# Readerless matmuls, unsplit scores of two head groups, and four key tiles weighed in one step

## The diff under test

It sets matmuls whose result nobody reads ("warm") on TensorE, 14 ahead of step 0 and 3 in each step before step 24 that has no other odd work. The scores of the first two head groups are made from unsplit float32 rows: 16 rows of a slot in place of 48, copied straight from the rotated q and k (half0) into the slots by both queues. The four key tiles of a head group are weighed in the last of its four steps instead of one, one and two. Beside that the first loads and splits come in smaller parts, the loads of the first three feed-forward weights are issued later, splits of later ones go from GpSimd to VectorE, block 0 has three banks for its output projection and transposes in place of one, and some work within a step changes places on ScalarE and VectorE. The diff, cut to its core:

```diff
+WHOLE = 2
+MOVES = 8
+WARM_FIRST, WARM_STEP = 14, 3
...
-RAW_STEP = (3, 6, 9) + tuple(FFN_AT + (4 * j - 6) // 3 for j in range(NRING, SLOTS))
+RAW_STEP = (7, 12, 17) + tuple(FFN_AT + (4 * j - 6) // 3 for j in range(NRING, SLOTS))
...
+        half0 = sb("half0", [P, 2, TB])
...
-        def first_group_high(eng, r):
+        def move_whole(eng, g, r):
             for j in range(2):
-                at = HALF * (r + 2 * j)
-                lo = SLOT * r
-                q, k = qk_hi[at:at + HALF].bitcast(F32), qk_hi[64 + at:64 + at + HALF].bitcast(F32)
-                eng.dma_start(qk_s[0][lo:lo + 16, 0, j].bitcast(F32), q).then_inc(qk_in[0], 16)
-                eng.dma_start(qk_s[0][lo + 16:lo + 32, 0, j].bitcast(F32), q).then_inc(qk_in[0], 16)
...
+                at, lo = HALF * (GH * g + r + 2 * j), SLOT * r
+                for qk in range(2):
+                    eng.dma_start(qk_s[g][lo:lo + HD, qk, j].bitcast(F32),
+                                  half0[64 * qk + at:64 * qk + at + HALF]).then_inc(qk_in[g], 16)
+
+        def misc_bank(kind, b, n):
+            if b == 0 and n == 1 and kind in "PN":
+                return ps_ffn[0 if kind == "P" else 1]
+            return ps_misc
...
-            sp.wait_ge(qk_high, 1)
-            first_group_high(sp, 0)
-            sp.wait_ge(qk_low, 1)
-            first_group_low(sp, 0)
+            sp.wait_ge(rope_sum, rotated(0, 0))
+            move_whole(sp, 0, 0)
             sp.wait_ge(first_done, 6)
             sp.dma_start(xT_raw[:], xT[1]).then_inc(xT_in, 16)
-            store_high(0, 0)
-            store_low(0, 0)
-            load_qk(0, 1)
+            for r in range(2):
+                move_whole(sp, 1, r)
             store_high(0, 1)
             store_low(0, 1)
...
+                        rows = slice(lo, lo + (HD if g < WHOLE else PARTS))
+                        q, k = src[rows, 0, j, i * P:(i + 1) * P], src[rows, 1, j, k0:k0 + 2 * P]
+                        if g < WHOLE:
+                            q, k = q.bitcast(F32), k.bitcast(F32)
+                        mm = pe.matmul(ps_score[r][:, j * 2 * P:(j + 1) * 2 * P], q, k, start=True, stop=True)
...
                 i = s % NT
-                if i == 0:
+                if i < NT - 1:
                     return
                 pe.wait_ge(mask_done, T + 1)
-                weigh(b, s // NT, i - 1)
-                if i == NT - 1:
-                    weigh(b, s // NT, i)
+                for j in range(NT):
+                    weigh(b, s // NT, j)
...
-            warm(zeros[:, 0:P], zeros[:, 4 * P:8 * P], 6)
-            pe.wait_ge(xT_ready, 1)
+            warm(ps_ffn[2], zeros[:, 0:P], zeros[:, 4 * P:8 * P], 3)
...
+            warm(ps_score[0], wq_hi[:, 0, 0:P], wq_hi[:, 1, 0:TB], WARM_FIRST)
+            pe.wait_ge(rope_read, 4)
             for T in range(STEP_END):
...
+                if T < FFN_AT and not late and not misc_uses(T, True):
+                    warm(ps_ffn[2], wq_hi[:, 0, 0:P], wq_hi[:, 1, 0:TB], WARM_STEP)
...
-            qk_top(0, 0)
-            act.wait_ge(qk_high, 1)
-            first_group_high(act, 1)
-            act.wait_ge(qk_low, 1)
-            first_group_low(act, 1)
+            act.wait_ge(rope_sum, rotated(0, 0))
+            move_whole(act, 0, 1)
             qk_top(0, 1)
...
+                for j in range(NRING, SLOTS):
+                    if T == RAW_STEP[j] + 1:
+                        weight_bottom(j)
```

More of the change, by code:

```diff
@@ L334, in build @@
         ps_half = (ps_tile[QK - 1], ps_y[0][0])
-        N_CONST = 11
+        N_CONST = 9
         const_in, const_set, zero_set = sem("const_in"), sem("const_set"), sem("zero_set")
+        turns_in, x0_in, x0_hi, x0_split = sem("turns_in"), [sem("x00_in"), sem("x01_in")], sem("x0_hi"), sem("x0_split")
         wattn_in = [sem("wq0_in"), sem("wq1_in"), sem("wo_in")]
@@ L386, in qk_count, with halves_made, rotated @@
         def qk_count(g):
-            return 64 * (g // NQK + 1) + (20 * 16 if g % NQK == 0 else 0)
-        def first_group_high(eng, r):
-            for j in range(2):
-                at = HALF * (r + 2 * j)
-                lo = SLOT * r
-                q, k = qk_hi[at:at + HALF].bitcast(F32), qk_hi[64 + at:64 + at + HALF].bitcast(F32)
-                eng.dma_start(qk_s[0][lo:lo + 16, 0, j].bitcast(F32), q).then_inc(qk_in[0], 16)
-                eng.dma_start(qk_s[0][lo + 16:lo + 32, 0, j].bitcast(F32), q).then_inc(qk_in[0], 16)
[L398 to L408, removed]
+            return 64 * (g // NQK + 1) + (16 * MOVES - 64 if g % NQK < WHOLE else 0)
+        def halves_made(b, hf):
+            return 2 * b + hf
+        def rotated(b, hf):
+            return 2 * b + hf + 1
+        def move_whole(eng, g, r):
+            for j in range(2):
+                at, lo = HALF * (GH * g + r + 2 * j), SLOT * r
[6 more added lines that the diff above has]
+            return ps_misc
         block = ctx.enter_context(nc.Block())
@@ L415, in _ @@
             sp.dma_start(wq_f[:, 0], wqkv[:, 0]).then_inc(wattn_in[0], 16)
-            sp.dma_start(xT_raw[:], xT[0]).then_inc(xT_in, 16)
+            for kc in range(KD):
+                sp.dma_start(xT_raw[:, kc], xT[0][:, kc]).then_inc(x0_in[kc], 16)
             sp.dma_start(wq_f[:, 1], wqkv[:, 1]).then_inc(wattn_in[1], 16)
-            for dst, src in ((cos_s, cos), (sin_s, sin), (bias_s, bias), (lower_f, lower), (upper_f, upper),
+            for dst, src in ((cos_s, cos), (sin_s, sin)):
+                sp.dma_start(dst[:], src).then_inc(turns_in, 16)
+            for dst, src in ((bias_s, bias), (lower_f, lower), (upper_f, upper),
                              (ident_s, ident), (s1_s, s1), (s2_s, s2), (sh1_s, sh1), (sh2_s, sh2), (s3_s, s3.broadcast_to([P, D]))):
@@ L425, in store_high @@
             def store_high(b, hf):
-                n = 2 * b + hf
-                sp.wait_ge(qk_high, n + 1)
-                src = half1_hi if n == 1 else qk_hi
+                sp.wait_ge(qk_high, halves_made(b, hf))
+                src = half1_hi if b == 0 else qk_hi
                 if b > 0:
@@ L432, in store_high @@
                         sp.wait_ge(qk_in[g % NQK], qk_count(g))
-                lo = 32 if n == 0 else 0
-                for rows, parts in ((slice(lo, 64), slice(0, 2)), (slice(64 + lo, 128), slice(0, 3, 2))):
+                for rows, parts in ((slice(0, 64), slice(0, 2)), (slice(64, 128), slice(0, 3, 2))):
                     sp.dma_start(rows_d[hf][rows, parts],
-                                 src[rows].bitcast(F32).unsqueeze(1).broadcast_to([64 - lo, 2, 2, TB])
+                                 src[rows].bitcast(F32).unsqueeze(1).broadcast_to([64, 2, 2, TB])
                                  ).then_inc(qk_out, 16)
             def store_low(b, hf):
-                sp.wait_ge(qk_low, 2 * b + hf + 1)
-                src, lo = half1_lo if b == 0 and hf == 1 else qk_lo, 32 if b == 0 and hf == 0 else 0
-                for rows, part in ((slice(lo, 64), 2), (slice(64 + lo, 128), 1)):
+                sp.wait_ge(qk_low, halves_made(b, hf))
+                src = half1_lo if b == 0 else qk_lo
+                for rows, part in ((slice(0, 64), 2), (slice(64, 128), 1)):
                     sp.dma_start(rows_d[hf][rows, part], src[rows].bitcast(F32)).then_inc(qk_out, 16)
@@ L448, in load_qk @@
                 g, hf = 4 * b + hg, hg // 2
-                sp.wait_ge(qk_out, QK_STORES * (2 * b + hf + 1))
+                sp.wait_ge(qk_out, QK_STORES * halves_made(b, hf))
                 wait_count(sp, score_done, 8 * (g - 2))
@@ L557, in load_s @@
                     sp.wait_ge(rope_read, 4 * NB)
-                    sp.wait_ge(qk_low, 2 * NB)
+                    sp.wait_ge(qk_low, halves_made(NB - 1, 1))
                 sp.dma_start(wa[m][:], wh2[m]).then_inc(wa_in[m], 16)
@@ L582, in _ @@
             for T in range(STEP_END):
+                for hf in range(2):
+                    b = att_block(T, QK_B[hf] + 3)
+                    if b is not None and b > 0:
+                        store_high(b, hf)
+                        store_low(b, hf)
                 for j in range(SLOTS):
@@ L596, in _ @@
                     load_qk(0, 2)
[L597 to L603, removed]
                 for hg in range(NG):
@@ L698, in project_v, with project_out @@
                 return mm
-            def project_out(pair):
+            def project_out(acc, pair):
                 for u in range(2):
@@ L717, in misc_free @@
                 kind, b, n = MISC[no - 1]
+                if b == 0 and n == 1 and kind in "PN":
+                    n = 0
                 if kind in "AB":
@@ L729, in misc @@
                 no = MISC_NO[kind, b, n]
-                misc_free(no)
+                acc = misc_bank(kind, b, n)
+                if acc is ps_misc:
+                    misc_free(no)
                 if kind in "AB":
-                    pe.wait_ge(xT_ready, b + 1)
+                    pe.wait_ge(xT_ready, b)
                     for kc in range(KD):
```

(130 more changed lines are left out.)

36 lines of the change are left out of this document (7 added, 29 removed).

## What the kernel has to compute

```python
q, k, v = split(x @ Wqkv)                      # 16 heads of 16
q, k = apply_rope(q, k)
allowed = (dist <= 0) & (dist >= -(w - 1))     # w = 128, dist = key - query
weights = softmax(where(allowed, q @ k.T / sqrt(16), -inf))
x = layernorm(x + (weights @ v) @ Wout)
h = silu(x @ w1.T * w1_s) * (x @ w2.T * w2_s)  # 256 -> 1024, twice
h = gelu(h @ h1.T * h1_s)                      # 1024 -> 1024
h = gelu(h @ h2.T * h2_s)                      # 1024 -> 1024
out = layernorm(x + h @ w3.T * w3_s)           # 1024 -> 256
```

## Baseline

| | before |
|---|---|
| median of 3 runs | 1311.42 us (1309.05 to 1312.45) |
| the profiled execution's own time | 1305.13 us |
| its span in the profile | 1303.3 us |
| TensorE matmul busy | 1247.2 us, 96 % |
| VectorE, ScalarE, GpSimd busy | 801.5, 646.5, 535.3 us |
| mean granted TensorE clock | 0.973 of full speed |

### One profiled run, no edit

How to read it: one execution, slowest core, us unless ns; L and a number is a source line. 1 busy time by engine, 2 the same in 40 slices (tenths; PEclk the granted TensorE clock), 3 DMA queues, 4 the chain that set the end, 5 groups by cost and what they waited for, 6 DMA issues and landing times.

```text
span 1303.3 us, 21529 instructions
## 1 busy us (share of the span) xinstructions
PE 1247.2 (96%) x7140; PEld 988.3 (76%) x7140; DVE 801.5 (61%) x1498; ACT 646.5 (50%) x1857; POOL 535.3 (41%) x549
## 2 busy tenths in 40 slices
PE   5678999999999999999999999999999999999997
PEld 3445768777777777777777777788888888888886
DVE  5778745764765774775684672417767557557554
ACT  3665654643554564455364462247484373364332
POOL 2553765442452353353254571228734204204201
PEclk8768999999999999999999999999999999999999
DMA  5874599588578579579669977788895674674521
GB/s 142 249 204 97 158 304 314 186 254 272 192 209 296 192 205 307 173 208 300 214 183 311 316 281 250 282 290 309 280 407 169 207 275 157 205 272 159 178 97 49
DMA packets 111134, 298.32 MB, mean 229 GB/s; under 512 B 13552, under 2 KB 22384, under 8 KB 110896
## 3 DMA queue, kind: packets, MB, share of 16 engines
q1 hardware_dynamic: 110736, 296.55, 69.4%
q10 hardware_dynamic: 288, 0.39, 0.1%
HBM read 206.72 MB, written 81.00 MB: 221 GB/s over the span
## 4 chain that ended last, share of the span: by engine, by line
PE 88%; DMA 3%; POOL 3%; SPq 2%; ACT 2%; DVE 1%; issue 1%; ACTq 0%; DVEq 0%; POOLq 0%
PE bank L852 39%; PE bank L985 23%; PE bank L919 7%; PE bank L776 5%; PE bank L789 4%; PE bank L762 4%; PE bank L687 3%; PE bank L707 2%; PE bank L696 1%; POOL ring_lo L1604 1%; DMA ring_raw<-in_wffn 1%; DMA qk_d<-qk_lo 1%; PE bank L746 1%; DMA xT_raw<-in_xT 1%; ACT prob L1038 1%
## 5 line engine op out<-in xcount | busy, mean ns | idle before, releaser
L985 PE MATMUL bank<-op_hi,wc 128*128 128x512 f32 x880 | 281.4, 390 | 0.0
L1631 POOL TENSOR_TENSOR prob<-prob,inv 128x512 f32<-128x512 f32 x128 | 133.0, 1041 | 193.6 <-DVE inv L1299 193.6
L852 PE MATMUL bank<-h_hi,ring_hi 128*128 128x512 f32 x512 | 207.1, 405 | 3.3 <-POOL ring_lo L1604 2.9
L852 PE MATMUL bank<-h_hi,ring_lo 128*128 128x512 f32 x512 | 201.2, 393 | 0.0
L852 PE MATMUL bank<-h_lo,ring_hi 128*128 128x512 f32 x512 | 199.9, 390 | 0.0
L1038 ACT ACTIVATE prob<-merged_s,low 128x128 f32<-128x128 f32 x512 | 198.4, 398 | 0.2 <-DVE low L1279 0.2
L985 PEld LDWEIGHTS bank<-op_hi,wc 128*128 128x128 f32 x880 | 165.5, 188 | 33.4
L1028 ACT ACTIVATE merged_s<-bank 128x256 f32<-128x256 f32 x192 | 63.1, 381 | 253.5 <-PE bank L762 253.3
L985 PE MATMUL bank<-op_lo,wc 128*128 128x512 f32 x440 | 171.9, 391 | 0.0
L1275 DVE COPY_PREDICATED merged_s<-take_s,bank 128x256 f32<-128x256 uint8 x192 | 74.0, 439 | 89.8 <-ACT merged_s L1028 88.5
L1371 DVE TENSOR_TENSOR op_lo<-r,op_hi 128x512 fp32r<-128x512 f32 x112 | 96.7, 868 | 50.1 <-ACT op_hi L1117 49.9
(11 more groups left out here) (135 smaller groups left out, 2487.1 us busy)
## 6 DMA issues: line engine op xcount, KB each, us to landing
ring_hi<-w_hi_d SPq DMA_DIRECT2D x84, 512.0 KB, 5.3
ring_lo<-w_lo_d SPq DMA_DIRECT2D x84, 512.0 KB, 6.5
wc<-wc_d SPq DMA_DIRECT2D x84, 512.0 KB, 3.6
qk_s<-qk_d SPq DMA_DIRECT2D x124, 192.0 KB, 4.9
h_d<-h_s SPq DMA_DIRECT2D x64, 256.0 KB, 5.7
r<-h_d SPq DMA_DIRECT2D x64, 256.0 KB, 5.7
qk_d<-qk_hi SPq DMA_DIRECT2D x28, 512.0 KB, 6.6
wc_d<-wc SPq DMA_DIRECT2D x28, 512.0 KB, 5.3
```

Of the source, the lines that this page charges most:

```text
L852: mm = pe.matmul(acc[:, :], w, a, start=(first and n == 0), stop=(last and n == 2))
L985: mm = pe.matmul(ps_tile[m][:, :], wt, a, start=(o in OPENS and kk == 0 and n == 0), stop=(kk == QK - 1 and n == 2), skip_group_check=True)
L1631: pool.tensor_tensor(p[:], p[:], inv[T % 2][:].unsqueeze(2).broadcast_to([P, GH, P]), ALU.mult).then_inc(prob_ready, 1)
```

## Measured

Run time went down by 0.83%.

The changed kernel takes 1299.67 us (median of 7 runs, 1296.68 to 1303.58) against 1309.95 us of the kernel before in the same runs (1306.99 to 1312.45): a ratio of 0.9917 with a 95 % interval of 0.990 to 0.9934. It is faster by 10.3 us, where 1284 us, 26 us less than before, was forecast; the time lies 0.7 us above the upper end of the range. The profiled execution of the kernel before (1305.13 us) was quicker than all its timed ones, that of the changed kernel (1299.93 us) was a usual one, so the two spans, 1303.3 and 1298.1 us, are only 5.2 us apart.

A forecast was written before the change was run, and what follows sets the result against it. Up to about 126 us queues, VectorE and GpSimd were taken to bound, then TensorE to the end of attention. 1311 us less 16 (start) and 11 (weighing) gave 1284 us, range 1268 to 1299.

The forecast's parts named there:

- the start of the kernel: Start, up to about 126 us: removed waits and a faster pace of the steps were to save 16 us in sum.
- the weighing: Full stretch: weighing four key tiles in one batch saves 0.26 to 0.70 us a group, 7 to 18 us, taken as 11.
- only TensorE's own time counts: From about 126 us to the end of attention: TensorE is full, so work on other engines was given no cost.
- The earlier first step: Start: the first group's copies fall from twelve issues on one queue to four, so step 0 comes about 7 us earlier.
- The second wait: Start: TensorE's 4.8 us wait for the next group's slot, read as the second group's; 4 us to be saved.
- the pace of the steps: Start: the steps were to run faster by 5 us, bounded from below by VectorE, 77 % of it work.
- hidden behind VectorE: Start: three warm matmuls of about 0.23 us in a free step and four-pass scores in eight steps, taken to cost nothing.
- a clock nearer to 1: Start: the added TensorE work was to bring the granted clock, 0.67 to 0.77 before, nearer to 1; no gain priced.
- The parts that were to stay: End of the kernel: the last 540 us were to stay as they were.

## Afterwards

### Why the forecast was too low

The forecast was 1284 us, 16 us from the start of the kernel and 11 us from the weighing, with everything else at no cost. Measured were 1299.67 us.

**The main cause of the gap is a line of the diff that the sum left out.** In the step loop of ScalarE the change moves the exponentials of a step ahead of the copy of v out of its PSUM bank. In the next step the output projection of the earlier block wants that bank. In the kernel before, the copy was done only 0.1 us after TensorE came to the bank, so it had no time to spare; in the changed kernel 1.64 us of exponentials stand ahead of the copy, and TensorE waits 2.2 us in most blocks, 13.0 us in six waits over the trace. (0.57 us of such a wait comes with the batch, which takes the weighing out of the step that filled this time before.) With the copy of v put first again and nothing else changed, the kernel took 1286.3 us, 13.4 us less; with the order of the change put into the kernel before, that kernel took 1321.0 us, 10.7 us more. The forecast said of the time from the start of the feed-forward part to the end of attention that only TensorE's own time counts there. That is the step that failed. It described the kernel before, in which TensorE was idle for 0.1 us of the 96 us from 376 us on, and it made every move on the other engines look free. But a full engine is full only as long as each other engine delivers ahead of it: a move that makes a delivery later by more than its slack becomes a wait at once.

**The measured outcome itself**, 10.3 us faster, is what that order leaves of the rest: a kernel with all of the change but that order is 23.4 us faster than the one before (1286.3 against 1309.7 us), and the order takes 13.4 us of it back. That 1286.3 us lies only 2.3 us from the forecast is in part luck: the readerless matmuls, a gain of 7.4 us without a price in the sum, stand against gains that were put too high. Between the traces this kernel wins 12.6 us up to step 25 (the first step behind a whole step of feed-forward pieces), where 16 us were forecast, and 8.9 us from there to the second stage, where 11 us were. Two parts of the gain are shown. Step 0 begins at 19.6 us in place of 27.0 us in the traces, where the wait of 10.0 us for the first slot became 0.6 us. And the readerless matmuls are worth 7.4 us: without them the kernel took 1307.1 us, and the granted clock from 40 to 100 us went from 0.89 back to 0.76 and 0.68. The smaller loads, the moved weight splits and the extra banks of block 0 were not run by themselves.

**The earlier first step** was forecast at 7 us, from twelve issues on a queue that become four, and came to 7.4 us. Right.

**The second wait and the pace of the steps** were put at 4 and 5 us. The wait of 4.8 us went, but it was misread: in the trace it stands at 90.0 us, ahead of step 16, and belongs to the first group of the next block, not to the second group. Of the two little came: from step 0 to step 25 the kernel before needs 105.5 us and the changed one 104.8 us, so 0.7 us in place of 9. The second step of the argument that failed is here, that the new work on TensorE would be "hidden behind VectorE". From 15 to 40 us TensorE is busy for 24.3 of 25 us after the change, VectorE for 14.0, and the scores of a step, in full float32, take 1.13 us at full clock and 2.08 us at the lower one. With these scores in one float32r pass (0.50 us at full clock) the kernel took 1296.3 us, 3.4 us less. In the trace step 25 came 7.4 us earlier, but some 3 us of that can be the clock of one execution: two kernels with the same program up to step 24 also came to step 25 at 120.2 and 123.2 us. The forecast took the pace from VectorE's share of 77 % between 40 and 100 us, an average that says nothing of steps 1 to 7, where the new work was put. The Trainium skill says in "FP8 and Floating Point Precision", section TensorE Precision Notes, that true FP32 takes four passes through the array. Here the four matmuls of a step took 2.3 times as long at full clock (1.13 against 0.50 us), so the trace agrees that they cost more than twice as much, but does not show four.

**The readerless matmuls** (0.7 us of work in a free step) were counted as a cost that hides, with "a clock nearer to 1" in a half-sentence without a price. The direction was right, the term was missing from the sum, and it was one of the largest: 7.4 us by the medians, 3.9 us between the two traces.

**The weighing**: the estimate of 0.26 to 0.70 us a group came from the price of a second tile in the same step (0.22 us), and 0.28 us was measured, 1.93 against 1.65 us. The mechanism was right and the size was at the lower end: 26 groups give 7 us, not 11. In the changed kernel even that does not arrive whole. With the weighing undone the part from step 25 to the second stage was only 4.5 us longer, since the wait for v fell from 2.2 to 1.6 us along with it; and the time, 1301.0 us, could not be told from 1299.7 us. In 16 steps near the end of attention, where no v is copied any more, the batch saves 1.2 us for four groups (95.2 against 96.4 us), the 0.28 us a group in full. What it is worth over the whole kernel once the copy of v stands first was not timed by itself.

**The parts that were to stay** did: the second stage takes 408 us from its first matmul to the end of the span in all eight traces.

What stays open: the traces of the kernel before and of the changed one are 5.2 us apart and the medians 10.3 us, so 5 us of the measured gain stand in no trace. Nor is it shown how much of the start is the change and how much the clock of one execution.

### What to carry to other kernels

When a diff moves work on an engine that isn't the bound, look for the release that now comes later: who reads that bank or buffer next, in which step, and by how much the release had been early. Here the trace of the kernel before gave the answer: its chain of waits went through the copy of v (0.54 us), with 0.1 us of standing still behind it. In a stretch where the bounding engine has almost no idle time, a move on another engine can only cost or do nothing, and its price, each time, is about the delay less the time that the release had to spare. And cost new work by the share of the engine in the very steps where it is put, at the clock of these steps, not by the mean of the stage.

### What had not been expected of the hardware

A wait of 2.2 us cost more than 2.2 us in some blocks. With the batch a block should take 102.4 - 1.1 + 2.2 - 0.1 = 103.4 us, and in the changed kernel some blocks took 103.3 us, others 104.8 and 105.5 us. In one of the long ones the granted clock was 1.00 up to the wait and 0.75 in the 4 us from 306 to 310 us that begin within it, so part of that stretch ran at 1.2 in place of 2.4 GHz; with the copy of v first the clock was 1.00 in all stretches from 280 to 568 us, and all blocks took 101.8 us. After waits of 1.6 us in the kernel before with the exponentials first, the blocks grew by 1.6 us and no more. But the length of the wait does not settle it: in the changed kernel with the old weighing the waits were 1.6 us too, and two blocks took 103.9 us, two others 105.4 us, with a clock of 0.57 and 0.64 in the 4 us around the ends of their waits (407 to 411 and 512 to 516 us). What decides whether the clock falls is not shown.

Work that keeps TensorE busy also did not prevent every fall of the clock. In the changed kernel TensorE was busy without a gap from 25 to 35 us and had 0.50 there (before it, from 15 to 25 us, it had been busy for 9.3 of 10 us at 0.98):

```profile
20.00:25.00 5.00, 4.89 (x30) 3.18 (x26) 3.15 (x7) 2.35 (x11) 1.60 (x1) 0.97 0.41 100
25.00:30.00 5.00, 5.00 (x18) 2.88 (x16) 2.46 (x7) 3.06 (x13) 4.37 (x3) 0.50 1.01 233
30.00:35.00 5.00, 5.00 (x23) 3.95 (x22) 2.04 (x6) 3.48 (x17) 1.04 (x1) 0.50 0.93 305
```
